# Three tiles of 112 rows in the last group, and ScalarE copies of x into PSUM for the additions of the last stage

### What is the reference?

```python
edge_index = jnp.stack([src, dst])
h = jnp.maximum(_layernorm(x, axis=-1), 0.0)
x = x + _L0_gnn_ref(h, edge_index, W1, b1, W2, b2)      # two GCN convolutions: segment_sum(h[src], dst)
h = jnp.maximum(_layernorm(x, axis=-1), 0.0)
x = x + _L1_gnn_ref(h, edge_attr_64, edge_index, ...)   # below
# _L1_gnn_ref
h = jnp.concatenate([x[dst], x[src], e], axis=-1) @ W_pre + b_pre
# mean, min, max and standard deviation of h over the edges of each target,
out = jnp.concatenate([x, out], axis=-1) @ W_post + b_post
out = out @ W_lin + b_lin
```

### What was edited?

The last group becomes three tiles of 112 rows. Each stream has one indirect DMA less, and the group's operations on TensorE are cut to that shape; its rows are loaded and stored by DMAs of their own, the columns that hold indices and degrees are copied in two parts, and the unused fourth tile's degrees are set to 1.

In the last stage ScalarE copies the rows of x at both ends of a group's edges from SBUF into the PSUM bank pL (lift), and the two additions of both_ends read x from there, and the other operand from SBUF as before. The bank is the one in which the transposed hd tiles lay (pH); pH now shares a bank with pCat, so TensorE transposes hd after ScalarE has copied catT, and after finals, and ScalarE copies hdT after normal3.

```diff
 NB = -(-N // ROWS)
 NTAIL = (N - (NB - 1) * ROWS) // BT
 EP = G * GROUP
-ETAIL = (E - (G - 1) * GROUP) // TILES
+LAST_TILES = -(-(E - (G - 1) * GROUP) // P)
+LAST_ROWS = (E - (G - 1) * GROUP) // LAST_TILES
 APART = 8
-DEFAULT = EP
+DEFAULT = E
...
+def tiles_of(g):
+    return LAST_TILES if g % G == G - 1 else TILES
+
+
+def rows_of(g):
+    return LAST_ROWS if g % G == G - 1 else P
+
+
+def spots(g, k):
+
+    return slice(k, rows_of(g) * tiles_of(g), tiles_of(g))
+
...
-        pCat, pC, pH, pR, pM, pX = (ps[:, q, :] for q in range(6))
+        pCat, pC, pL, pR, pM, pX = (ps[:, q, :] for q in range(6))
+        pH = pCat
+        pL = pL.rearrange("p (h k f) -> p h k f", h=2, f=D)
...
             def sources(g):
                 b, q = divmod(g, BATCH)
...
                     pool.wait_ge(xs_stored[b % XS_N], 16 * (b // XS_N))
                     pool.wait_ge(h_ready, BATCH * (b - XS_N) + q + 1)
                 settle(pool)
-                for k in range(TILES):
-                    gather(XS[b % XS_N][:, q * TILES + k, :], xaug_d, src_i[:, k, g:g + 1], xs_gathered[b % XS_N][q])
+                p = rows_of(g)
+                for k in range(tiles_of(g)):
+                    gather(XS[b % XS_N][0:p, q * TILES + k, :], xaug_d, src_i[0:p, k, g:g + 1], xs_gathered[b % XS_N][q])
...
             def own(g):
                 if g >= Y_N:
                     pool.wait_ge(summed, g - Y_N + 1)
                 settle(pool)
-                for k in range(TILES):
-                    gather(Y[g % Y_N][:, k, :], hop2, slots_i[:, g, k:k + 1], hop2_gathered[g % Y_N])
+                p = rows_of(g)
+                for k in range(tiles_of(g)):
+                    gather(Y[g % Y_N][0:p, k, :], hop2, slots_i[0:p, g, k:k + 1], hop2_gathered[g % Y_N])
 
             def results(g):
                 pool.wait_ge(out_ready, g + 1)
                 settle(pool)
-                for k in range(TILES):
-                    scatter(out, sidx_i[:, k, g:g + 1], o_rows[g % O_N][:, k, :], results_scattered[g // BATCH % 3])
+                p = rows_of(g)
+                for k in range(tiles_of(g)):
+                    scatter(out, sidx_i[0:p, k, g:g + 1], o_rows[g % O_N][0:p, k, :], results_scattered[g // BATCH % 3])
 
...
             def finals(j):
                 pe.wait_ge(msT_ready, j + 1)
                 need(pe, final_order, 2 * j)
-                for k in range(TILES):
-                    mm(pF[:, k, 0:3 * D], r2[j % R2_N][:, k:GROUP:TILES], f_xn[:, :], stop=False)
-                    mm(pF[:, k, 0:3 * D], hdT[j % R2_N][:, k * P:(k + 1) * P], f_h[:, :], start=False, stop=False)
-                    ins = mm(pF[:, k, 0:3 * D], msT[j % 2][:, k * P:(k + 1) * P], f_ms[:, :], start=False)
+                p = rows_of(j)
+                for k in range(tiles_of(j)):
+                    mm(pF[0:p, k, 0:3 * D], r2[j % R2_N][:, spots(j, k)], f_xn[:, :], stop=False)
+                    mm(pF[0:p, k, 0:3 * D], hdT[j % R2_N][:, k * P:k * P + p], f_h[:, :], start=False, stop=False)
+                    ins = mm(pF[0:p, k, 0:3 * D], msT[j % 2][:, k * P:k * P + p], f_ms[:, :], start=False)
                 ins.then_inc(final_done, 1)
...
             def inputs(j):
...
                 pe.wait_ge(ec_loaded[b % 2], 64 * (b // 2) + 16 * groups_in(b))
                 need(pe, hdT_ready, j)
                 settle(pe)
-                for k in range(TILES):
-                    ins = T(pCat[:, k:GROUP:TILES], cat[b % 2][:, q * TILES + k, :], ident[:, :])
+                p = rows_of(j)
+                for k in range(tiles_of(j)):
+                    ins = T(pCat[:, spots(j, k)], cat[b % 2][0:p, q * TILES + k, :], ident[0:p, 0:p])
                 ins.then_inc(catT_done, 1)
+
+            def targets(j):
+                pe.wait_ge(catT_ready, j + 1)
                 for k in range(TILES):
                     ins = T(pH[0:D, k * P:(k + 1) * P], hd[j % 2][:, k, :], ident[:, :])
                 ins.then_inc(hdT_done, 1)
...
             def back(j):
                 pe.wait_ge(sums_scanned, j + 1)
...
                 if i >= 6:
                     finals(i - 6)
                 if 2 <= i < G + 2:
+                    targets(i - 2)
                     messages(i - 2)
                 if 5 <= i < G + 5:
...
+            def lift(i):
+
+                b, q = divmod(i, BATCH)
+                part = slice(q * TILES, (q + 1) * TILES)
+                act.wait_ge(xb_loaded[b % XB_N], 48 * (b // XB_N + 1) + 16 * (b == EB - 1))
+                need(act, summed, i)
+                A(pL[:, 0, :, :], XSb[b % XB_N][:, part, 0:D], ACT.Copy)
+                A(pL[:, 1, :, :], XDb[b % XB_N][:, part, :], ACT.Copy).then_inc(lifted, 1)
+
             def squares_in(j):
 
                 act.wait_ge(msg_done, j + 1)
...
                 act.wait_ge(catT_done, j + 1)
                 need(act, msg_done, j - 1)
                 A(catT[j % 2][:, :], pCat[:, :], ACT.Copy).then_inc(catT_ready, 1)
+
+            def targets(j):
                 act.wait_ge(hdT_done, j + 1)
                 act.wait_ge(ones_set, 1)
                 need(act, final_done, j - R2_N + 1)
...
                 need(act, final_done, j - 1)
                 A(msT[j % 2][:, :], pM[:, :], ACT.Copy).then_inc(msT_ready, 1)
 
+            lift(0)
             for i in range(G + 6):
                 if 3 <= i < G + 3:
...
+            lift(0)
             for i in range(G + 6):
                 if 3 <= i < G + 3:
                     squares_in(i - 3)
...
                     inputs(i - 2)
                 if 1 <= i <= G:
                     normal3(i - 1)
+                if 2 <= i < G + 2:
+                    targets(i - 2)
                 if i < G:
                     root3(i)
                 if 4 <= i < G + 4:
                     spread_root(i - 4)
+                if i + 1 < G:
+                    lift(i + 1)
 
 
         @block.vector
...
             V.memset(w_pair[:, :], 0.0)
             V.memset(ones3[:, :], 1.0)
             V.memset(brow[:, :, :], 0.0)
+            V.memset(frec[:, :, :, G - 1:G], 1.0)
...
             def both_ends(i):
                 b, q = divmod(i, BATCH)
                 part = slice(q * TILES, (q + 1) * TILES)
-                dve.wait_ge(xb_loaded[b % XB_N], 48 * (b // XB_N + 1))
-                V.tensor_tensor(x2[i % X2_N][:, TILES:, :], XDb[b % XB_N][:, part, :], HB[b % XB_N][:, part, :], ALU.add)
-                dve.wait_ge(hop2_gathered[i % Y_N], 16 * all_sources(i % Y_N) + 64 * (i // Y_N + 1))
-                V.tensor_tensor(x2[i % X2_N][:, 0:TILES, :], XSb[b % XB_N][:, part, 0:D], Y[i % Y_N][:, :, :],
+                dve.wait_ge(lifted, i + 1)
+                V.tensor_tensor(x2[i % X2_N][:, TILES:, :], pL[:, 1, :, :], HB[b % XB_N][:, part, :], ALU.add)
+                dve.wait_ge(hop2_gathered[i % Y_N], 16 * (all_sources(i % Y_N) + own_before(i + 1, i % Y_N)))
+                V.tensor_tensor(x2[i % X2_N][:, 0:TILES, :], pL[:, 0, :, :], Y[i % Y_N][:, :, :],
                                 ALU.add).then_inc(summed, 1)
 
```

More of the change, by code:

```diff
@@ L43 @@
 RUN = 4
-assert N == (NB - 1) * ROWS + NTAIL * BT and E == (G - 1) * GROUP + ETAIL * TILES
+COUNTED = TILES * (G - 1) + LAST_TILES
+assert N == (NB - 1) * ROWS + NTAIL * BT and E == (G - 1) * GROUP + LAST_ROWS * LAST_TILES
 STEPS = 2 * G
@@ L47, with tiles_in, sources_before, own_before @@
 BYTES = {F32: 4, I32: 4, U32: 4, F16: 2, BF16: 2}
+def tiles_of(g):
[4 more added lines that the diff above has]
+    return slice(k, rows_of(g) * tiles_of(g), tiles_of(g))
+def tiles_in(batch):
+    return sum(tiles_of(g) for g in range(BATCH * batch, BATCH * batch + groups_in(batch)))
 def ends_before(n):
     at = TURN.index(n)
-    return sum(groups_in(TURN[t]) * TILES for t in range(at % 3, at, 3))
+    return sum(tiles_in(TURN[t]) for t in range(at % 3, at, 3))
 def all_ends(k):
-    return sum(groups_in(n) * TILES for n in TURN[k::3])
+    return sum(tiles_in(n) for n in TURN[k::3])
 def all_sources(n):
-    return TILES * sum(groups_in(bq % EB) > n % BATCH for bq in range(n // BATCH, 2 * EB, XS_N))
+    return sources_before(2 * EB, n // BATCH, n % BATCH)
+def sources_before(end, k, q):
+    return sum(tiles_of(BATCH * (bq % EB) + q) for bq in range(k, end, XS_N) if q < groups_in(bq % EB))
+def own_before(end, n):
+    return sum(tiles_of(g) for g in range(n, end, Y_N))
+def results_before(end, k):
+    return sum(tiles_in(b) for b in range(k, end, 3))
+def hop_stores(end, k):
+    return sum(1 + (bq % EB == EB - 1) for bq in range(k, end, 2))
 def groups_in(batch):
@@ L118, in gnn @@
         xaug_d = nc.dram_tensor("xaug_d", (N, W), F32).ap()
-        hop1 = nc.dram_tensor("hop1", (EP + P * APART, D), F32).ap()
-        hop2 = nc.dram_tensor("hop2", (EP + P * APART, D), F32).ap()
+        hop1 = nc.dram_tensor("hop1", (DEFAULT + P * APART, D), F32).ap()
+        hop2 = nc.dram_tensor("hop2", (DEFAULT + P * APART, D), F32).ap()
         xsrc_d = nc.dram_tensor("xsrc_d", (EB * P, BT * W), F32).ap()
```

(111 more changed lines are left out.)

### What did one profiled run look like?

One profiled execution on the slowest core, in us unless ns is written; L12 is line 12 of the kernel. 1 busy time (PEld: TensorE's weight loads), 2 busy tenths in 40 slices (PEclk: granted clock), 3 DMA queues, 4 the chain that ended last, 5 costly groups with the idle time before them and its releaser, 6 DMA issues. The chain is left out here.

```text
span 2484.7 us, 36490 instructions
## 1 busy us (share of the span) xinstructions
PE 1945.9 (78%) x8910; PEld 1515.0 (61%) x8910; DVE 1677.6 (68%) x7419; ACT 1286.8 (52%) x3671; POOL 1884.5 (76%) x1970
## 2 busy tenths in 40 slices
PE   3899100999999974999898937998787878787875
PEld 1222100777777763777777725887676767676765
DVE  4999411777777753666666618998686867677773
ACT  0000231777777752444444418887576767676752
POOL 7777777777777777777777777777777777777777
PEclk9999555555555555555555558999898989898988
DMA  6421895455554552474444334344342424333210
GB/s 133 134 55 52 305 407 181 120 150 153 143 150 142 142 152 69 124 218 116 116 117 121 106 96 112 119 125 116 85 124 78 124 80 121 84 117 84 78 36 20
DMA packets 236520, 310.77 MB, mean 125 GB/s; under 512 B 120880, under 2 KB 164055, under 8 KB 236310
## 3 DMA queue, kind: packets, MB, share of 16 engines
q1 hardware_dynamic: 134302, 194.49, 24.0%
q0 software_dynamic: 62720, 61.82, 12.1%
q10 hardware_dynamic: 39288, 52.13, 6.3%
HBM read 194.26 MB, written 116.75 MB: 125 GB/s over the span
## 5 line engine op out<-in xcount | busy, mean ns | idle before, releaser
L560 POOL DMA_INDIRECT out_dram<-xdrow,sidx_i x392 | 386.3, 986 | 119.4 <-issue 117.9
L556 POOL DMA_INDIRECT Y<-hop,slots_i x392 | 377.4, 963 | 119.5 <-issue 118.8
L556 POOL DMA_INDIRECT XS<-hop,slots_i x392 | 370.0, 944 | 119.5 <-issue 115.5
L556 POOL DMA_INDIRECT XS<-xaug_d,src_i x392 | 369.9, 944 | 119.5 <-issue 116.4
L556 POOL DMA_INDIRECT xdrow<-in_x_dram,dst_i x360 | 347.9, 966 | 109.7 <-issue 109.7
L655 PEld LDWEIGHTS ps<-w,S 65*128 65x128 f32 x1568 | 385.5, 330 | 0.2
L655 PE MATMUL ps<-w,S 65*128 65x64 f32 x1568 | 382.1, 422 | 0.0
L1225 DVE TENSOR_TENSOR_SCAN S<-kp,S,ps 64x512 f32<-64x512 bf16 x194 | 244.9, 1263 | 182.3 <-PE ps L740 182.3
L895 ACT ACTIVATE h<-XD,shift,rstd 128x64 f32<-128x64 f32 x784 | 278.6, 428 | 0.0
L655 PE MATMUL ps<-f_xn,r 128*128 128x192 f32 x784 | 251.9, 403 | 4.1 <-DVE t L1325 3.3
L655 PE MATMUL ps<-w_pair,dT 128*128 128x128 f32 x784 | 239.5, 461 | 0.0
(11 more groups left out here) (229 smaller groups left out, 3955.0 us busy)
## 6 DMA issues: line engine op xcount, KB each, us to landing
xaug_d<-xa ACTq DMA_DIRECT2D x48, 520.0 KB, 11.5
XD<-in_x_dram SPq DMA_DIRECT2D x48, 512.0 KB, 5.0
hop<-zb SPq DMA_DIRECT2D x48, 512.0 KB
out_dram<-XD SPq DMA_DIRECT2D x48, 512.0 KB, 5.4
masks<-masks_d SPq DMA_DIRECT2D x24, 1024.0 KB
xl<-in_x_dram ACTq DMA_DIRECT2D x36, 512.0 KB, 9.6
xsrc_d<-XS SPq DMA_DIRECT2D x24, 520.0 KB, 5.3
XSb<-xsrc_d SPq DMA_DIRECT2D x24, 520.0 KB, 4.0
```

Of the source, the lines that this page charges most:

```text
L556: pool.indirect_dma_start(dest, None, table, bass.IndirectOffsetOnAxis(ap=index.bitcast(U32), axis=0)).then_inc(done, 16)
L560: pool.indirect_dma_start(table, bass.IndirectOffsetOnAxis(ap=index.bitcast(U32), axis=0), source, None, bounds_check=N - 1, oob_is_err=Fa ...
```

### How fast was the old version?

| | |
|---|---|
| time, median of 3 runs (lowest to highest) | 2487.47 us (2487.0 to 2487.97) |
| the profiled execution: time, span of its trace | 2487.02 us, 2484.7 us |
| busy over the span: TensorE, VectorE, ScalarE, GpSimd | 1945.9, 1677.6, 1286.8, 1884.5 us |
| busy from 1470 to 2400 us: TensorE, VectorE, ScalarE, GpSimd | 775.01, 703.79, 639.48, 708.16 us |
| granted TensorE clock from 1470 to 2400 us | 0.92 |
| indirect DMAs of GpSimd: xdrow gathers, each of the four other streams | 360 (in the page's group), 392 |
| the longest wait of GpSimd in any stream | 0.6 us (xdrow), 0.3 us elsewhere |
| the last scatter, issued at 2482.01 us | 0.97 us |

### What was predicted before the run?

The prediction took GpSimd's queue of indirect DMAs to bound the kernel from end to end. From 2487.5 us it took 6.3 for five fewer DMAs and 9 for the additions, giving 2472 us, range 2467 to 2480.

### Did it help?

Faster: a run takes 0.58% less time than it did.

The changed kernel takes 2472.26 us (median of 4 runs, 2472.02 to 2472.63) against 2487.23 us (2485.36 to 2487.97) of the kernel before beside it: 15.0 us less, a ratio of 0.9942 with a 95% interval of 0.993 to 0.9955. The profiled execution has a span of 2470.2 us, against 2484.7.

The account below looks back on a forecast made before the run.

Parts of the forecast that it names:

- The bound: GpSimd's five streams of indirect DMAs bound the kernel end to end, with no wait longer than 0.3 us of issue.
- The smaller last group: Last group of three tiles instead of four: each of five streams loses one DMA of about 1.26 us, 6.3 us.
- The additions: Last stage: both_ends' two VectorE additions of SBUF tiles hold up GpSimd's DMAs; about 10 us, counted as 9.
- the 13.7 us: Last stage's DMA excess: gathers 7.4 us, scatters about 6; additions about 10, the rest stream switches and final's last addition.
- covers the start: Last stage: a gather whose start an addition of two SBUF tiles covers takes 1.14 us; under a PSUM-reading scan, 0.94.
- What was added: ScalarE, last stage: two copies of about 0.39 us per group, fitting beside its 6.5 us within GpSimd's 10.2.
- The feared case: ScalarE's late copies delay VectorE's additions; loop passes GpSimd's 10.2 us per group, giving about 2530 us; chance of slower 0.03.
- The sum: Whole kernel: 2487.5 - 6.3 - 9 = 2472 us, range 2467 to 2480; chance of faster 0.92.
- the second term: Last stage: relief of GpSimd's DMAs from both_ends' additions of two SBUF tiles, counted as 9 us.

### Why was the prediction right?

**The bound.** The prediction held that GpSimd's queue of indirect DMAs sets the time from end to end, because it never waited longer than an issue of 0.3 us (one of its waits was 0.6 us; nothing hangs on it). That is right: the span fell by 14.5 us, and GpSimd's busy time and issues by 14.7.

**The smaller last group, forecast 6.3 us.** Five DMAs of 1.25 to 1.29 us each are gone. With the three tiles alone, on a chip where the kernel before took 2490.07 us, it took 2483.56: 6.5 us less, with the mean duration of the last stage's DMAs about as before (gathers 961 ns against 963, scatters 986 both times). Nothing else of that half of the change shows in the time.

**The additions, forecast 9 us. This is the main cause: 7 to 9 of the 15.0 us.** A VectorE addition that reads two SBUF tiles holds up an indirect DMA of GpSimd, if it is running when the DMA is about 0.12 us old, until the addition ends. In the kernel before that was up to 0.26 us on a DMA of 0.94 or 0.97 us, and 0.14 us in the mean for the 70 DMAs that began 0.04 to 0.24 us after such an addition. With one operand in PSUM the same mean is 0.003 us (46 DMAs). So the mean gather of the last stage fell from 963 to 948 ns and the mean scatter from 986 to 979 ns, (15 + 7) ns x 391 = 8.6 us. With the copies and the additions from PSUM alone, the last group left at four tiles, the kernel gained 6.9 us; with the whole change but both additions reading SBUF again, copies and order kept, the gain was 6.5 us and not 15.0, the gathers at 961 ns. So it is the operand's place that pays, neither ScalarE's copies nor the new order of the loop, and the additions on VectorE are no faster for it (417 and 416 ns).

**The size of that term.** The prediction gave the two additions about 10 of the 13.7 us by which the DMAs of the last stage exceed undisturbed ones, and counted only 9, as the last addition of final (the one that writes the result rows), still of two SBUF operands, might take something back. Read DMA by DMA, the two cost 9.1 us before and nothing after, and the last addition rose from 1.1 to 2.3 us: 7.9 us net. Both errors are small, but the split of 10 out of 13.7 was a guess that no row of the prediction's bore out. What the prediction had loosely is the condition: it spoke of an addition that "covers the start" of a DMA. It is the instant 0.12 us later that counts, and an addition that has only just begun when the DMA starts costs it nothing.

**What was added.** The forecast was two copies of 0.39 us per group, with room for them, since ScalarE is busy 6.5 us per group and GpSimd needs 10.2. The 6.5 is a slip: it divides the stretch from 1470 to 2400 us by all 98 groups, while GpSimd's 729 DMAs there are those of 91, so ScalarE was busy 7.0 us per group. The room was there all the same. The copies took 0.369 and 0.367 us, and ScalarE's busy time between 1470 and 2400 us rose from 639.48 to 706.68 us. The longer loop was taken up by VectorE's wait for the gathers, which shrank from 179.0 to 152.9 us; at the end VectorE was 12.2 us ahead of the last group's scatters instead of 12.9. The feared case, in which the copies come late and push the loop past GpSimd's pace, was far off: VectorE still waited 152.9 / 98 = 1.6 us per group for the gathers.

**The sum.** 2472 us was forecast, 2472.26 measured. Part of the exactness is luck: the second term was a guess between 0 and 13.7 us, and on the chip where the kernel before took 2490.07 us the two halves, each alone, gave 6.5 and 6.9 us, 13.4 together and not 15.

### What carries over to other kernels?

Where GpSimd's queue is the bound, look at the spread of its durations, not only at their mean: a mean 19 ns over another stage's was 22 DMAs in 392 of over 1.05 us, each beside a VectorE operation with two SBUF operands. Moving one operand to PSUM costs an engine with time to spare a copy and leaves the VectorE operation as long as it was, and still it frees the queue; an operation left with two SBUF operands may meet more DMAs once its neighbours are gone. An engine that reads as "issue" from end to end is also where the count of instructions is worth cutting, padding in a last group first.

Two SBUF tiles are not the only form to look for. The gathers of the x rows at the targets (xdrow) average 966 ns too in the kernel before and 967 after, though no addition of this change is near them. The long ones lie in the first 280 us, and there they go with a VectorE TENSOR_SCALAR that compares one fp16 tile (128x784, about 0.43 us) with a scalar per row. In the kernel before, between 40 and 280 us, 76 of the 83 such gathers with this operation running 0.12 us after their start took over 0.99 us (mean 1.007). The 84 with the smaller comparison (128x128) or nothing running then took 0.944 in the mean, and none over 0.95. No run changed this place, so the cause is not shown.

### What was not expected of the hardware?

The hold-up goes both ways. When an addition of two SBUF operands begins just ahead of the DMA, within about 0.04 us, the DMA keeps its length and the addition takes 0.46 to 0.50 us instead of 0.42. In the changed kernel the last addition of final did so at 1658.36 us (0.50 us; the gather from 1658.40 us took 0.99, the usual for the first after a switch), and at 1801.56 and 2093.87 us it took 0.49 us. The 13 additions with x in PSUM that began so in the changed kernel took 0.41 to 0.43 us.

After every switch between the two streams the first two DMAs are longer, whatever VectorE does, before as after: in the changed kernel the first two scatters of a run take 1.01 and 0.99 us, then 0.97, and the first two gathers 0.99 and 0.97 us, then 0.94. Only the very first run of gathers, which follows on other gathers, begins at 0.94. No run here tells why. It is 43 switches of about 0.06 us, some 2.7 us in all, and the change left them.
